# The encoder's own SyncE program issues the first loads, and three items of the delta mixer move in the order of work

**Trace summary.** One profiled execution on the slowest core, in us unless ns is written; L12 is line 12 of the kernel. 1 busy time (PEld: TensorE's weight loads), 2 busy tenths in 40 slices (PEclk: granted clock), 3 DMA queues, 4 the chain that ended last, 5 costly groups with the idle time before them and its releaser, 6 DMA issues. The chain is left out here.

```text
span 2548.3 us, 66460 instructions
## 1 busy us (share of the span) xinstructions
PE 2245.8 (88%) x28016; PEld 1478.0 (58%) x28016; DVE 1734.2 (68%) x4306; ACT 1082.8 (42%) x2033; POOL 977.8 (38%) x880
## 2 busy tenths in 40 slices
PE   3999999999999999999998699999467776688698
PEld 1566666666666666666665366666255555433465
DVE  2787777777777777777777355555477662377576
ACT  1454444444444444444443233333243332465465
POOL 2255455545554555455455401110222120476211
PEclk9999999999999999999999799999677775799799
DMA  4000000000000000000000000000000000200000
GB/s 155 2 2 2 2 2 2 2 2 2 2 2 1 2 2 14 38 2 2 2 1 2 0 1 1 1 1 1 0 4 4 4 4 3 93 0 1 5 14 17
DMA packets 13928, 25.12 MB, mean 10 GB/s; under 512 B 2240, under 2 KB 10816, under 8 KB 12864
## 3 DMA queue, kind: packets, MB, share of 16 engines
q1 hardware_dynamic: 13632, 20.87, 2.3%
HBM read 18.77 MB, written 2.10 MB: 8 GB/s over the span
## 5 line engine op out<-in xcount | busy, mean ns | idle before, releaser
L753 DVE TENSOR_TENSOR enc_sm<-enc_b_sc,enc_cm 128x2048 f32<-128x2048 f32 x192 | 439.7, 2290 | 156.5 <-PE enc_b_sc L450 156.4
L659 ACT ACTIVATE enc_hid<-enc_b_b,wts_cols 128x512 f32<-128x512 f32 x192 | 132.0, 687 | 254.1 <-PE enc_b_b L570 254.1
L581 PEld LDWEIGHTS enc_b_a<-wts_mats,enc_hid 128*128 128x128 f32 x1536 | 196.0, 193 | 73.3 <-issue 57.9
L465 PE MATMUL enc_b_o<-enc_sm,enc_vx 128*32 128x128 f32 x6144 | 226.7, 277 | 8.4 <-DVE enc_sm L753 8.3
L465 PEld LDWEIGHTS enc_b_o<-enc_sm,enc_vx 128*32 128x32 f32 x6144 | 159.2, 110 | 123.5 <-issue 123.2
L450 PE MATMUL enc_b_sc<-enc_qx,enc_kf 32*128 32x256 f32 x3072 | 220.5, 401 | 2.5 <-DVE enc_sm L753 1.3
L570 PE MATMUL enc_b_b<-enc_h1T,wts_mats 128*128 128x512 f32 x384 | 211.7, 634 | 3.3 <-ACT enc_h1T L702 1.7
L581 PE MATMUL enc_b_a<-wts_mats,enc_hid 128*128 128x128 f32 x1536 | 213.7, 283 | 0.0
L450 PEld LDWEIGHTS enc_b_sc<-enc_qx,enc_kf 32*128 32x128 f32 x3072 | 139.1, 184 | 96.0 <-issue 72.4
L1157 DVE TENSOR_TENSOR moe_hid<-moe_b_v,moe_act 128x512 f32<-128x512 f32 x128 | 88.3, 690 | 147.6 <-ACT moe_act L1077 147.6
L1077 ACT ACTIVATE moe_act<-moe_b_g 128x512 f32<-128x512 f32 x128 | 76.5, 597 | 219.3 <-PE moe_b_v L1032 219.2
(11 more groups left out here) (347 smaller groups left out, 5162.6 us busy)
## 6 DMA issues: line engine op xcount, KB each, us to landing
fir_tz<-in_dlt_long SPq DMA_DIRECT2D x4, 1024.0 KB, 9.0
wts_mats<-in_enc_mats SPq DMA_DIRECT2D x5, 768.0 KB, 9.9
wts_rows<-in_enc_rows SPq DMA_DIRECT2D x6, 448.0 KB, 9.5
top_resid<-in_x SPq DMA_DIRECT2D x8, 256.0 KB, 7.3
wts_mats<-in_moe_up SPq DMA_DIRECT2D x1, 2048.0 KB, 8.7
out_y<-moe_row SPq DMA_DIRECT2D x8, 256.0 KB, 2.3
wts_mats<-in_moe_down SPq DMA_DIRECT2D x1, 1024.0 KB, 10.7
late_up<-in_moe_up SPq DMA_DIRECT2D x1, 576.0 KB, 11.2
```

The lines of the kernel that those rows point to most:

```text
L465: ins = pe.matmul(where[r], vx[:, b, t, 8 * f + 2 * r + par, :], sm[:, t % 2, r, 2 * f + par, :], start=(f == 0 and par == 0), stop=(par = ...
L581: ins = pe.matmul(b_a[:, t * D:(t + 1) * D], hid[:, f, t * P:(t + 1) * P], mats[:, layer(it), C_W2 + f * D:C_W2 + (f + 1) * D], start=(f = ...
L659: act.activation(hid[:, f, :], b_b[:, :], ACT.Relu, bias=cols[:, layer(it), K_BF1 + f:K_BF1 + f + 1]).then_inc(hid_ready, 1)
L753: dve.tensor_tensor(sm[:, t % 2, :, :, :], b_sc[:, :, :].rearrange("p r (j i) -> p r j i", j=4), cm[:, :].unsqueeze(1).unsqueeze(1).to_bro ...
```

**Old kernel.**

| | before |
|---|---|
| median of 3 runs | 2546.45 us (2544.63 to 2551.07) |
| the profiled execution | 2549.96 us, span 2548.3 us |
| PE / PEld busy | 2245.8 us (88%) / 1478.0 us (58%) |
| DVE / ACT / POOL busy | 1734.2 (68%) / 1082.8 (42%) / 977.8 us (38%) |
| mean granted TensorE clock | 0.934 of full speed |

**Reference program.**

```python
x = x + encoder(layernorm(x))      # 6 post-norm layers: causal linear attention (16 heads of 8,
                                   #   features exp(+-u - |x|^2/2)), LayerNorm, ReLU FFN 128-512-128, LayerNorm
x = x + moe0(layernorm(x))         # 8 experts, top 2
x = x + delta_mixer(layernorm(x))  # below
x = x + moe1(layernorm(x))         # 8 experts, top 2, and a shared one

def delta_mixer(h):                # reference, shortened
    q, k, v = (silu(conv4(h @ w.T)) for w in (q_w, k_w, v_w))
    beta = maximum(sigmoid(h @ b_w.T), 1e-6)
    # per chunk of 32 tokens, 4 heads of 32, k and q normalised:
    #   T = inv(I + strict_lower(kb @ k.T)); u = T @ (v*beta); w = T @ kb
    #   u_adj = u - w @ S; out = q @ S + lower(q @ k.T) @ u_adj; S = S + k.T @ u_adj
    short, long = fir(v, 5 taps), fir(v, 64 taps)
    # gate MLP on h and per-head statistics mixes short, long, out and v; RMS norm; output projection
```

**Change tried.** The loading stage is gone. Its transfers are issued by the SyncE program of the encoder's block, in another order: group 0, columns, first attention weights, group 1, row constants of layer 0, groups 2 and 3, FFN weights of layer 0, the other groups, the other layers, the mixer. The identity is made at the head of the encoder's GpSimd program. `vx` is cleared in two halves, and the power of the first norm stands between the halves; waits on the later masks move to their first uses. VectorE makes the mask constants before the moments of group 0. In the mixer, `turn_short` and `keep_short` (transpose of the short filter's result, and its copy) move from the end of group b's iteration to the start of the next one; ScalarE copies the turned input (`turned`) ahead of `gated_values`; and while no group is in stage c, `keys` with its padding and the query convolution run earlier.

```diff
--- before.py
+++ after.py
@@ -67,29 +67,6 @@
                          a["x"][g * G:(g + 1) * G, :].rearrange("(t p) c -> p t c", p=P)).then_inc(self.loaded[g], 16)
 
 
-def begin_loads(nc, a, tokens, weights, mixer, resid, ident, ngroups):
-
-    with ExitStack() as ctx:
-        s = Space(nc, ctx, "ld")
-        zeroed, ident_ready = s.sem("zeroed"), s.sem("ident_ready")
-        block = s.block()
-
-        @block.sync
-        def _(sp):
-            tokens.fetch(sp, a, resid, range(1))
-            weights.fetch_first(sp, a)
-            tokens.fetch(sp, a, resid, range(1, ngroups))
-            weights.fetch_others(sp, a)
-            mixer.fetch(sp, a)
-
-        @block.gpsimd
-        def _(pool):
-            pool.memset(ident[:, :], 0.0).then_inc(zeroed, 1)
-            pool.wait_ge(zeroed, 1)
-            pool.affine_select(out=ident[:, :], in_=ident[:, :], compare_op=ALU.not_equal, fill=1.0,
-                               base=0, pattern=[[-1, P]], channel_multiplier=1).then_inc(ident_ready, 1)
-
-
 NL = 6
 NH = 16
 DH = 8
@@ -121,7 +98,8 @@
     def fetch_first(self, sp, a):
         sp.dma_start(self.cols[:, :, :], a["enc_cols"]).then_inc(self.cols_in, 16)
         sp.dma_start(self.mats[:, 0, 0:C_W1], a["enc_mats"][:, 0, 0:C_W1]).then_inc(self.mats_in[0], 16)
-        self.fetch_rows(sp, a, 0)
+
+    def fetch_ffn(self, sp, a):
         sp.dma_start(self.mats[:, 0, C_W1:], a["enc_mats"][:, 0, C_W1:]).then_inc(self.ffn_in, 16)
 
     def fetch_others(self, sp, a):
@@ -237,7 +215,7 @@
                            scale=self.rstd[:, g % 2, t:t + 1], bias=self.shift[:, g % 2, t:t + 1]).then_inc(self.applied, 1)
 
 
-def encoder(nc, w, tokens, a, x, resid, ident, nlayers=NL, ngroups=8):
+def encoder(nc, w, tokens, mixer, a, x, resid, ident, nlayers=NL, ngroups=8):
 
     last = nlayers * ngroups
     mats, rows, cols = w.mats, w.rows, w.cols
@@ -307,6 +285,7 @@
         b_o0, b_o1, b_a, b_b = (s.ps(n) for n in ("b_o0", "b_o1", "b_a", "b_b"))
         b_o = (b_o0, b_o1)
 
+        ident_step, ident_ready = s.sem("ident_step"), s.sem("ident_ready")
         pool_const, masks_ready, dve_const, om_ready, consts_ready, beb_ready = (s.sem(n) for n in (
             "pool_const", "masks_ready", "dve_const", "om_ready", "consts_ready", "beb_ready"))
         xt_done, q_done, k_done, v_done, phi_done, kt_done, st_done, sc_done, av_done, wo_done, \
@@ -326,6 +305,15 @@
 
         @block.sync
         def _(sp):
+            tokens.fetch(sp, a, resid, range(1))
+            w.fetch_first(sp, a)
+            tokens.fetch(sp, a, resid, range(1, 2))
+            w.fetch_rows(sp, a, 0)
+            tokens.fetch(sp, a, resid, range(2, 4))
+            w.fetch_ffn(sp, a)
+            tokens.fetch(sp, a, resid, range(4, ngroups))
+            w.fetch_others(sp, a)
+            mixer.fetch(sp, a)
             sp.wait_ge(x_ready, 4 * ngroups)
             w.fetch_experts(sp, a)
             sp.wait_ge(w.experts_in, 32)
@@ -341,6 +329,11 @@
                 ins.then_inc(pool_const, 1)
                 pool.wait_ge(pool_const, n)
 
+            pool.memset(ident[:, :], 0.0).then_inc(ident_step, 1)
+            pool.wait_ge(ident_step, 1)
+            pool.affine_select(out=ident[:, :], in_=ident[:, :], compare_op=ALU.not_equal, fill=1.0,
+                               base=0, pattern=[[-1, P]], channel_multiplier=1).then_inc(ident_ready, 1)
+            step(pool.memset(mhalf[:, :], -0.5))
             step(pool.memset(ones[:, :], 1.0))
             step(pool.affine_select(out=own[:, 0, :], in_=ones[:, :], compare_op=ALU.is_ge, fill=0.0, base=0,
                                     pattern=[[-DH, NH]], channel_multiplier=1))
@@ -350,16 +343,17 @@
                                     pattern=[[-MF, 8]], channel_multiplier=1))
             pool.affine_select(out=hm[:, :], in_=hm[:, :], compare_op=ALU.is_ge, fill=0.0, base=MF - 1,
                                pattern=[[MF, 8]], channel_multiplier=-1).then_inc(masks_ready, 1)
+            step(pool.memset(vx[:, 0, :, :, :], 0.0))
             step(pool.memset(cm[:, :], 1.0 / MF))
             pool.affine_select(out=cm[:, :], in_=cm[:, :], compare_op=ALU.is_ge, fill=0.0, base=0,
                                pattern=[[1, P]], channel_multiplier=-1).then_inc(masks_ready, 1)
-            step(pool.memset(vx[:, :, :, :, :], 0.0))
             for b in range(2):
+                if b == 1:
+                    first.power(pool, 0, mhalf[:, :])
+                    step(pool.memset(vx[:, 1, :, :, :], 0.0))
                 for par in range(2):
                     pool.memset(vx[:, b, :, par::2, 16 + DH * par:24 + DH * par], 1.0).then_inc(masks_ready, 1)
                 pool.memset(vc[:, b, :, :, 16:32], 1.0).then_inc(masks_ready, 1)
-            step(pool.memset(mhalf[:, :], -0.5))
-            first.power(pool, 0, mhalf[:, :])
 
             pool.wait_ge(consts_ready, 1)
 
@@ -458,6 +452,8 @@
                 if t == 1:
                     pe.wait_ge(st_ready, it + 1)
                 pe.wait_ge(sm_ready, 4 * it + t + 1)
+                if it == 0 and t == 0:
+                    pe.wait_ge(masks_ready, 8)
                 for f in range(2):
                     where = [b_o[t % 2][32 * r:32 * r + 32, f * P:(f + 1) * P] for r in range(4)]
                     for par in range(2):
@@ -639,7 +635,7 @@
                 if prev:
                     turn_hidden(i - 1)
 
-            pe.wait_ge(masks_ready, 8)
+            pe.wait_ge(ident_ready, 1)
             for i in range(-1, last + 2):
                 iteration(i)
 
@@ -786,6 +782,8 @@
                                   ).then_inc(q_ready, 1)
 
             def value(it):
+                if it == 1:
+                    dve.wait_ge(masks_ready, 8)
                 if it % ngroups == 0:
                     dve.wait_ge(w.rows_in[layer(it)], 16)
                 dve.wait_ge(v_done, it + 1)
@@ -871,9 +869,6 @@
                 if att:
                     normalise(i, 2)
 
-            first.moments(dve, 0)
-            first.variance(dve, 0)
-            dve.wait_ge(w.cols_in, 16)
             dve.wait_ge(masks_ready, 1)
             dve.tensor_tensor(own[:, 1, 0:8], own[:, 0, 0:8], own[:, 0, 8:16], ALU.add).then_inc(dve_const, 1)
             dve.tensor_reduce(pm[:, :], hm[:, :].rearrange("p (a j) -> p j a", j=2), AX.X, ALU.add
@@ -886,20 +881,23 @@
             dve.tensor_scalar(own[:, 1, 8:16], own[:, 1, 0:8], -1.0, None, ALU.mult).then_inc(dve_const, 1)
             dve.wait_ge(dve_const, 2)
             dve.wait_ge(consts_ready, 3)
+            first.moments(dve, 0)
+            first.variance(dve, 0)
+            dve.wait_ge(w.cols_in, 16)
             for sign in range(2):
                 dve.tensor_tensor(
                     om[:, :, :].rearrange("p l (a m) -> p l a m", m=MF)[:, :, :, DH * sign:DH * sign + DH],
                     cols[:, :, K_OM:K_OM + DH].unsqueeze(2).to_broadcast([P, nlayers, 8, DH]),
                     own[:, 1, 8 * sign:8 * sign + 8].unsqueeze(1).unsqueeze(3).to_broadcast([P, nlayers, 8, DH]),
                     ALU.mult).then_inc(om_ready, 1)
+            first.shifts(dve, 0)
             dve.tensor_scalar(osq[:, :].rearrange("p (a m) -> p a m", m=MF),
                               own[:, 1, 0:8].unsqueeze(2).to_broadcast([P, 8, MF]), -0.5, None, ALU.mult
                               ).then_inc(om_ready, 1)
             dve.tensor_scalar(epsb[:, :], pm[:, 1:2], 1e-6, None, ALU.mult).then_inc(consts_ready, 1)
             dve.tensor_scalar(bks[:, :], cols[:, :, K_BK], scale, None, ALU.mult).then_inc(consts_ready, 1)
-            first.shifts(dve, 0)
             dve.wait_ge(consts_ready, 5)
-            dve.wait_ge(masks_ready, 8)
+            dve.wait_ge(masks_ready, 5)
             for i in range(-1, last + 3):
                 iteration(i)
 
@@ -1575,6 +1573,8 @@
                     turn_input(g_a)
                 if valid(g_d - 1):
                     turn_output(g_d - 1)
+                if in_c:
+                    turn_short(g_c)
 
                 if in_d:
                     update(g_d, 0)
@@ -1591,6 +1591,8 @@
 
                 if in_d:
                     update(g_d, 1)
+                if in_a and not in_c:
+                    keys(g_a)
                 if in_b:
                     key_products(g_b, 0)
                 if in_d:
@@ -1599,7 +1601,7 @@
                     key_products(g_b, 1)
                 if in_d:
                     solve(g_d, 2)
-                if in_a:
+                if in_a and in_c:
                     keys(g_a)
 
                 if in_d:
@@ -1666,8 +1668,6 @@
                     far_rows(g_b, 1)
                 if in_d:
                     solve(g_d, 7)
-                if in_b:
-                    turn_short(g_b)
                 if in_d:
                     for m in range(6, 8):
                         attend(g_d, m)
@@ -1781,14 +1781,16 @@
                 in_a, in_b, in_c, in_d = valid(g_a), valid(g_b), valid(g_c), valid(g_d)
```

(16 more changed lines are left out.)

**Predicted.** The opening was taken as wholly on the path, the mixer as paced by VectorE's loop through GpSimd's rn. 2546.5 - 22 (start) - 4 (mixer) = about 2521 us, 8 in 10 between 2510 and 2530.

**Outcome.** The edit saved 1.1% of the run time.

| | before | after |
|---|---|---|
| median | 2545.54 us (4 runs, 2540.2 to 2551.07) | 2516.33 us (4 runs, 2515.11 to 2519.55) |
| ratio, 95% interval | | 0.9889 [0.9872, 0.9905] |
| the profiled execution | 2549.96 us, span 2548.3 us | 2516.79 us, span 2515.1 us |
| mean granted TensorE clock | 0.934 | 0.936 |

A forecast was written before the change was run, and what follows sets the result against it.

The forecast's parts named there:

- The removed loading stage: Kernel start: engines begin beside SyncE's issues, so the first product starts near 10 us instead of 32.01 us, 22 us earlier.
- The 5 us taken for the landing of group 0: Kernel start: group 0 of x, issued at 0.81 us, was taken as landed at about 5 us.
- The power of the first norm: Kernel start: no longer behind the 3.51 us clearing of vx; power, shift and scaling take about 3.5 us after 6.5 us.
- The start's gain: Opening before the encoder: lies wholly on the path to the end, so its 22 us count in full.
- TensorE's wait for the short filter: Mixer, iteration end: 2.20 us, some 17 us over 8 groups, mostly uncounted; worth perhaps 0.4 us per iteration, 3 us in all.
- The ramp: Mixer's ramp: earlier keys and convolution give 1 us at most.
- The rival: Mixer: moved transpose and copy delay the recurrence over 3 us in each of 8 iterations; about 2549 us; within 0.3%: 0.03.
- the mixer's 4 us: Mixer: forecast gain, 3 us from TensorE's lead plus at most 1 us from the ramp.

**Why the prediction was right, and which terms were off.**

- **The removed loading stage was said to bring the first product from 32 us to about 10 us, all of it on the path.** Right, and this is the main cause. The first product came at 9.59 us instead of 32.01 us. The new start alone, with the delta mixer's order of before, took 2524.5 us against 2546.6 us: 22.1 us of the 29.2 us measured (ratio 0.9921 [0.9895, 0.9947], that is 13.5 to 26.7 us). The 5 us taken for the landing of group 0 were an upper bound: its statistics began at 4.74 us, but behind VectorE's mask constants, and where they stood first they began at 3.66 us, when the transfer landed. The remaining SyncE issues, up to 22 us, held nobody. The new order of the transfers was not tried alone, but no engine waited for a transfer in the first 60 us.
- **The power of the first norm no longer behind the whole clearing of vx, as a part of these 22 us.** Right in mechanism, small in size: with vx cleared whole and VectorE's constants in their old order the power began at 8.51 us instead of 6.32 us and the first product 1.97 us later, but iteration 3 of the encoder started at 87.05 us against 87.02 us, and the time of 2519.2 us was 2.8 us higher with overlapping intervals.
- **The start's gain was taken as fixed from the first product on.** That step was too simple. In the profiled executions the lead grew from 22.4 to 27.8 us by iteration 3 of the encoder, and the cause is the level of TensorE's clock: equal products of 512 columns took 1.06 us before and 0.59 us after at the same point of the program. Over that stretch TensorE sat idle for 13.3 and 13.8 us, while the same 689 products kept it busy for 69.5 us before and 63.6 us after. With TensorE given unused transposes during the old loading stage and up to the first product, the products took 0.59 us there as well and iteration 3 came 4.3 us sooner, with loads and constants as before. The term is not firm: in eight profiled executions with the new start the stretch from first product to iteration 3 took between 75.5 and 80.4 us (before: 82.8 us, from one), and the medians show 22.1 us for the whole start, with an interval of 13.5 to 26.7 us. The Trainium skill, page "TensorE: Matmul & The Clock Gate", section "What's actually happening", tells of a level of 1.2 GHz when cold and 2.4 GHz when busy; the two durations here agree with these two levels, 1.06 us standing in a stretch with a granted clock of 0.50 and 0.59 us in one with 1.00 in the run with the unused transposes.
- **In the mixer most of TensorE's wait for the short filter was not counted, because the loop through residual 7, sums, rn (the norms' reciprocals, made on GpSimd), normalise and residual 1 does not contain it.** Right. TensorE's wait fell from 16.2 to 1.6 us, while at the boundary looked at VectorE's wait of 1.67 us for rn and the first residual taken right behind it stayed as they were. With the short filter's transpose and copy alone put back, TensorE waited 15.0 us for it, the kernel took 2522.1 us, 5.7 us more with overlapping intervals, and the mixer 2.75 us more in the trace; 3 us were forecast. The plainest sign is a pair with 72 unused transposes ahead of the mixer: with the old order TensorE waited 21.6 us for the short filter, with the new one 3.0 us, and the mixers took 333.3 and 334.8 us. Part of the idle time that the new order removes comes back as longer products: TensorE was 11.4 us less idle in the changed kernel's mixer than with the old order and the same start, and 5.6 us longer busy with the same products, at a mean granted clock of 0.73 instead of 0.75. Why the clock falls there was not tried.
- **The ramp (keys and query convolution run earlier while the mixer fills) was given at most 1 us.** Too low by the traces. With everything but the short filter's move, it took 81.15 us from the mixer's first product to the first residual that waits for the recurrence, against 83.8 us with the mixer's old order; the whole kernels took 2522.1 and 2524.5 us, a difference that their intervals do not tell from nothing. That it is the earlier query convolution which shortens VectorE's stretch in front of the first chunks is likely and not shown; ScalarE's earlier `turned` is in this number too and was not measured apart.
- **The rival, that the moved transpose and copy would push the recurrence back by 3 us an iteration.** It did not happen: the mixer took 347.2 us, against 353.0 us with the old order and the same start.

The sum gave a time 4.7 us too long (2521 us forecast, 2516.3 us measured). By the medians the missing part lies in the mixer, where 4 us were forecast and 8.2 us came; by the traces it lies mostly in the encoder's first iterations, where 5.4 us came that were not forecast, and the mixer gave 5.4 us against the kernel before and 5.8 us against its old order with the same start. The intervals do not decide between the two. That the mixer's 4 us were of the right size is in part luck. With 72 unused transposes at the head of the mixer the kernels with the two orders were only 3.0 us apart (2501.8 and 2504.9 us), and in their traces none of that was in the mixer, which took 334.8 us with the new order and 333.3 us with the old one. So the new order's worth depends on the clock and on the place of its instructions in the stream, and how much belongs to it for good stays open.

**What to carry to other kernels.**

A stage that only issues transfers costs its whole issue list when its end is a barrier: give the list to the queue's program of the first computing stage, order it by first use, and let each engine wait on its own semaphore. An idle time removed from one engine counts only as far as the loop that sets the pace runs through it; name that loop's waits (here VectorE's for rn from GpSimd) before pricing the idle time. A few microseconds more or less at a clock change, or from a moved instruction stream, are as large as many small reorderings, so judge such a reordering by its own stage's length and in more than one surrounding.

**What the runs showed of the hardware that was not expected.**

- **Work put on an idle TensorE ahead of a stage made the stage faster.** 72 transposes of 128x128, 10.1 us of unused work while TensorE waited for GpSimd, took the changed kernel from 2516.3 to 2501.8 us. The mixer's first products then took 1.12 us a pair instead of 2.08 us, its mean granted clock was 0.76 instead of 0.73, and its products kept TensorE busy for 234.8 instead of 245.4 us, which is most of the 12.5 us that the mixer became shorter. With the mixer's old order three traces separate this from the place of the instructions: the mixer took 353.0 us without transposes, 343.1 us with 72 of them ahead of the encoder (the stream moved as far, the mixer's first products still at the lower level), and 333.3 us with 72 at its own head. So each of the two gave about 10 us, by one execution of each kernel. In the new order 72 products of 32x32, 7.9 us of work, left the mixer's first products at the lower level and gave 3.1 us, within the intervals; how much of the missing gain is due to the kind of work is not shown, since they moved the stream by 144 products and not by 72.
- **TensorE stands still at regular distances in its instruction stream.** In the mixer it showed gaps of 1.0 to 2.6 us for which no other engine was the reason, and counted in product instructions of the trace many stand 254 to 256 apart, sometimes 128 (before: behind the 1289th, 1545th and 1799th, the 2433rd, 2688th and 2943rd, the 3832nd and 4087th of the mixer). Two from the timeline before:

```profile
1941.70 0.29 PE L1514 MATMUL dlt_c<-dlt_U,dlt_kn 32*32 32x32 f32 x13 [1.71 <-issue]
...
1949.11 0.32 PE L1503 MATMUL dlt_c<-dlt_R,dlt_X 32*32 32x32 f32 x3 [2.04 <-issue]
```

  With 256 products inserted ahead of the changed kernel's mixer, 13 of the 14 gaps above 0.9 us stood at the same instructions again. With 72 transposes inserted ahead of the encoder they fell elsewhere, the idle time without another engine's reason went from 41.0 to 23.9 us, and the unchanged mixer took 9.6 us less, although its first products ran at the same lower level; TensorE's busy time for it also fell, from 246.3 to 236.8 us, and no run separates the two. The Trainium skill, page "Runtime: NRT & Kernel Launch", section "Instruction fetch mechanics", says that an engine's instruction memory is refilled in blocks of 256 instructions, mostly hidden. A product has a weight load beside it in the trace, so 128 products are one such block by that page, and the distances agree with one and two blocks. That the refill is the cause of the gaps is not shown by a run; if it is, it is not hidden here.
- **GpSimd's clearing holds some of VectorE's small operations.** Before, a 128x8 operation beside the 3.51 us clearing took 3.34 us; beside the 1.80 us half it took 1.45 us:

```profile
23.85 3.34 DVE L886 TENSOR_SCALAR enc_own<-enc_own 128x8 f32<-128x8 f32 x1
```

```profile
3.21 1.45 DVE L881 TENSOR_SCALAR enc_own<-enc_own 128x8 f32<-128x8 f32 x1
```

  The Trainium skill, page "SBUF — State Buffer", section "SBUF: two separate sides", has the two engines share a port pair as an exclusive lock, held for the whole instruction, which VectorE needs in its 2-port modes, or for two SBUF inputs against a GpSimd operation that reads SBUF. Both durations end right behind the clearing (27.19 us against 27.10 us, 4.66 us against 4.56 us), which agrees. Not every operation is held: a SCALAR_TENSOR_TENSOR of 128x4 took 0.16 us at 7.60 us of the changed kernel, inside the second clearing (7.53 to 9.33 us), while the TENSOR_SCALAR of 128x128 behind it took 1.72 us.
